# A decoder layer on one core: the last expert rows by half units, and the next batch's inputs loaded at another place

## The chip, the core and the metric

The kernel runs on one core of a Trainium2 chip. The metric is the time of one execution on the device in microseconds (us), smaller is better. The engines of the core work at the same time and wait for each other by semaphores: TensorE (PE; its weight loads are PEld), VectorE (DVE), ScalarE (ACT), GpSimd (POOL) and SyncE (SP, which here only issues DMA). Data moves between memory and the on-chip buffers by 16 DMA engines; requests come from SP (hardware queue q1) and from POOL (software queue q0).

## What is computed

One decoder layer on 8 sequences of 512 tokens with 512 features: causal self-attention with 16 heads, attention to 120 context tokens per sequence, and a feed-forward part that adds a gated MLP and a product-key expert layer. After each part the residual is added and the sum normalised. In the expert layer each token picks, for each of 4 heads, 8 of 8192 experts; an expert has a "down" row and an "up" row of 512 numbers:

```python
down = down_embed[indices]; up = up_embed[indices]        # 32 rows of each for every token
w = jnp.einsum('btd,bthkd->bthk', hidden_states, down)
w = jax.nn.silu(w) * jax.nn.softmax(scores, axis=-1)
experts_states = jnp.einsum('bthk,bthkd->btd', w, up)
mlp = jax.nn.silu(hidden_states @ Wg.T) * (hidden_states @ Wu.T) @ Wd.T
return mlp + experts_states
x = _layernorm(x + _L0_ffn_ref(x, ...))
```

All of it is in 32-bit floating point.

## The kernel before

The kernel goes through the 8 sequences ("batches") one after the other. A batch has four stages on PE: projections and self-attention; the cross-attention; the search for the experts' keys (`similarities`); and the MLP in 16 chunks, where `gate_up(k)` (L615, 16 matmul instructions) is followed by `down(k - 1)` (L626, 8 instructions). `down(k)` needs `hid`, which DVE writes in `hidden(k)` (L1198).

**Expert rows.** The 512 tokens are 4 tiles of 128, with 32 expert rows for each token, so a batch has 128 "rows", each a gather of 128 x 4 KB = 512 KB by one indirect DMA that POOL issues (`gather`, L1332). They land in `rowsG`, which has 16 slots. Eight rows make a unit (16 units, 4 to a tile), four rows make a half unit. The work for a half unit in its wide form is:

- `product(q, half)` on DVE (L1088): four down rows times the token's features, one instruction of 128 x 2048. It waits until its four rows have landed;
- `expert_sums` and `expert_silu` on ACT (L746, L755): four sums and the silu;
- `weigh_half` on DVE (L1105): times the softmax weight, into `gall`;
- four additions of weighted up rows into `y3` on DVE (`add_row`, L1129). After each second one `rows_used` goes up, and POOL may gather two more rows into those slots.

This work runs beside other stages by a table of steps. Units 0 to 8 run beside the MLP of their own batch (`MLP_STEPS`), the other 7 beside the attention of the next one (`PLACES`).

**The end.** The last batch has no next one. After the loop the rows of units 9 to 15 (56 rows) are handled otherwise: DVE makes a diagonal matrix of each row's weights (`diags`, L1308, 128 x 128, two units of buffers), and PE multiplies it with the up row into the accumulators of the MLP (L728, two instructions per row), counting `rows_used` after each second row. Ahead of that stands `add_mlp` (L1190), which takes the MLP's sums out of the accumulators once the last `down` is done. DVE's order there is written out: three products, `add_mlp`, and then per unit q: the two products of unit q + 1, `weigh_half` twice, eight diagonals. After unit 10, tiles 0 and 1 are normalised (`finish`). At the end come the last additions (L1314), `finish` for tiles 2 and 3, and POOL's stores (L1339).

**The inputs of the next batch.** SP issues every load in program order, and a wait on SP holds all that stands behind it. The weights come in 512 KB pieces (`load`, L289) into `ring`, which has 6 places. At the head of each batch SP loads `xT` (1 MB, L315), `xres` (1 MB, L317) and `ctxT` (240 KB, L320) and then the first six pieces. SP reaches that head as soon as it has issued the last MLP piece, which waits for `down_done` of chunk 12. So these three loads are issued while PE still works on the last MLP chunks of the batch before. On POOL, `add_bias` adds to `xres` at the head of its own batch, behind the gathers of the MLP stage.

Of the kernel before, what the change touches and what calls it, by code (L numbers as in the profile page):

```python
# [43 lines left out]
EH = 4  # L44
KEYS = 128
TOPK = 8
# [17 lines left out]
GATHERS = TT * SEL  # L64
EUNITS = TT * EH
AHEAD = 2
HALF = TOPK // 2
WIDE_STEPS = 2 * (HALF + 2)
NARROW_STEPS = 2 * TOPK + 2
NOW_UNITS = 9  # L70
WIDE = NOW_UNITS + 1
# [77 lines left out]
def at(b, per_batch, k):  # L149

    return b * per_batch + k


def earlier(b):

    return not (isinstance(b, int) and b == 0)


def decoder_layer(nc, x_tok, x_feat, ctx_feat, pieces, keys, table, rows, cols, consts, out, NB=B):
    with ExitStack() as ctx:  # L160
        def sb(name, shape, dt=F32):
            return ctx.enter_context(nc.sbuf_tensor(name, shape, dt))
# [4 lines left out]
        def sem(name):  # L167
# [24 lines left out]
        ctxT = sb("ctxT", [P, CC, LKV])  # L192
# [67 lines left out]
        x_in, xT_in, ctx_in = sem("x_in"), sem("xT_in"), sem("ctx_in")  # L260
# [4 lines left out]
        spread_done, oproj_done, xt_done, k2_done, v2_done, q2_done = (sem(n) for n in (  # L265
            "spread_done", "oproj_done", "xt_done", "k2_done", "v2_done", "q2_done"))
# [10 lines left out]
        dots_ready, rows_used, out_ready = sem("dots_ready"), sem("rows_used"), sem("out_ready")  # L277
# [7 lines left out]
        @block.sync  # L285
        def _(sp):
            def load(k):

                sp.dma_start(ring[:, k % RING, :], pieces[PIECE_AT[k]]).then_inc(w_in[k % RING], 16)  # L289

            def swap(b, i):

                sp.wait_ge(sined_ready, at(b, 2 * CC, i + 1))
                for odd in range(2):
                    sp.dma_start(swapped[1 - odd:P:2, i % 2, :], sined[odd:P:2, i % 2, :]).then_inc(swap_in[i % 2], 16)


            sp.dma_start(xT[:, :, :], x_feat[0]).then_inc(xT_in, 16)
            load(0)
            for dst, src in ((identf[:, :], consts[:, 0:128]), (rotate[:, :], consts[:, 128:256]),  # L300
                             (cos[:, :], consts[:, 256:768]), (sin[:, :], consts[:, 768:1280]),
                             (vp[:, 0:128], consts[:, 1280:1408]), (vp[:, 128:128 + LKV], consts[:, 1408:1408 + LKV]),
                             (iota8[:, :], consts[:, 1536:1544]),
                             (keysT[:, :, :, :].rearrange("p a m k -> p (a m k)"), keys),
                             (bo_all[:, :], rows[0:1, :].to_broadcast([P, D])),
                             (bo2_all[:, :], rows[1:2, :].to_broadcast([P, D])),
                             (bv2_all[:, :], rows[2:3, :].to_broadcast([P, D])),
                             (bcols[:, 0, :], cols[:, 0:CC]), (bcols[:, 1, :], cols[:, CC:2 * CC])):
                sp.dma_start(dst, src).then_inc(const_in, 16)

            def batch(b):

                if earlier(b):
                    sp.wait_ge(oproj_done, at(b, 2 * TT, 0))
                    sp.dma_start(xT[:, :, :], x_feat[b]).then_inc(xT_in, 16)  # L315
                    sp.wait_ge(y_ready, at(b, 2 * TT, 0))
                sp.dma_start(xres[:, :, :], x_tok[b]).then_inc(x_in, 16)  # L317
                if earlier(b):
                    sp.wait_ge(v2_done, at(b, 1, 0))
                sp.dma_start(ctxT[:, :, :], ctx_feat[b]).then_inc(ctx_in, 16)  # L320

                for k in range(RING):
                    if earlier(b) and k % 3 < 2:
                        sp.wait_ge(gu_done, at(b, CHUNKS, 2 * (k // 3) - 2))
                    if earlier(b) and k % 3 == 2:
                        sp.wait_ge(down_done, at(b, CHUNKS, 2 * (k // 3) - 2))
                    if earlier(b) or k > 0:
                        load(k)

                swap(b, 0)  # L330
                swap(b, 1)
                sp.wait_ge(proj_done, at(b, 12, 6))
                load(W_Q2[0])
                load(W_Q2[1])
                sp.wait_ge(proj_done, at(b, 12, 7))
                load(W_O[0])
                swap(b, 2)
                sp.wait_ge(proj_done, at(b, 12, 8))
                load(W_O[1])
                for i in range(3, 7):  # L340
                    swap(b, i)
                sp.wait_ge(proj_done, at(b, 12, 11))
                load(W_K2[0])
                swap(b, 7)
                sp.wait_ge(proj_done, at(b, 12, 12))
                load(W_K2[1])

                sp.wait_ge(oproj_done, at(b, 2 * TT, TT))
                load(W_V2[0])
                load(W_V2[1])  # L350
                sp.wait_ge(k2_done, at(b, 1, 1))
                load(W_FQ[0])
                load(W_FQ[1])
                sp.wait_ge(v2_done, at(b, 1, 1))
                load(W_MLP)
                load(W_MLP + 1)
                for h in range(2):
                    sp.wait_ge(q2_done, at(b, CC, 2 * h + 2))
                    load(W_O2[h])
                sp.wait_ge(oproj_done, at(b, 2 * TT, 2 * TT))  # L360
                load(W_MLP + 2)
                load(W_MLP + 3)
                for h in range(2):
                    sp.wait_ge(qf_done, at(b, CC, 2 * h + 2))
                    load(W_MLP + 4 + h)

                for g in range(2, CHUNKS // 2):
                    sp.wait_ge(gu_done, at(b, CHUNKS, 2 * g - 2))
                    load(W_MLP + 3 * g)
                    load(W_MLP + 3 * g + 1)  # L370
                    sp.wait_ge(down_done, at(b, CHUNKS, 2 * g - 2))
                    load(W_MLP + 3 * g + 2)

            batch(0)
            with sp.Fori(1, NB) as b:
                batch(b)
            for t in range(TT):
                sp.wait_ge(out_done[t], 16 * NB)

# [543 lines left out]
        def _(dve):  # L923
# [155 lines left out]
            def product(b, q, half):  # L1079


                t = q // EH
                first = (q * TOPK + half * HALF) % SLOTS
                for slot in range(first, first + HALF):
                    g = q * TOPK + half * HALF + slot - first
                    dve.wait_ge(row_in[slot], at(b, 16 * (GATHERS // SLOTS), 16 * (g // SLOTS + 1)))
                rows_ = rowsG[:, first:first + HALF, 0:D]
                v.tensor_tensor(rows_, rows_, bc(x2[:, t, :], 1, [P, HALF, D]), ALU.mult).then_inc(prod_ready, 1)  # L1088
# [11 lines left out]
            def weigh_half(b, q, half):  # L1100

                t, h = divmod(q, EH)
                part = slice(h * TOPK + half * HALF, h * TOPK + (half + 1) * HALF)
                dve.wait_ge(silu_ready, at(b, SILUS, 2 * q + half + 1))
                link(v.tensor_tensor(gall[:, t, part], act_out[:, t, part], soft[:, t, part], ALU.mult))  # L1105
# [64 lines left out]
            def finish(b, tiles):  # L1170

                for t in tiles:
                    norm_stats(y3[:, t, :], t - tiles[0])
                norm_scale(len(tiles))
                for t in tiles:
                    norm_apply(y3[:, t, :], y3[:, t, :], t - tiles[0]).then_inc(out_ready, 1)
# [113 lines left out]
            batch(0, True)  # L1290
            with dve.Fori(1, NB) as b:
                batch(b, False)
            for h in range(2 * NOW_UNITS + 1, 2 * NOW_UNITS + 4):
                product(NB - 1, h // 2, h % 2)
            add_mlp(NB - 1, NOW)
            finished = range(NOW_UNITS // EH)
            for q in range(NOW_UNITS, EUNITS):
                if WIDE <= q < EUNITS - 1:
                    for half in range(2):
                        product(NB - 1, q + 1, half)  # L1300
                for half in range(2):
                    if q > NOW_UNITS or half > 0:
                        weigh_half(NB - 1, q, half)
                if q >= NOW_UNITS + 2:
                    dve.wait_ge(rows_used, at(NB - 1, GATHERS // 2, (q - 1) * TOPK // 2))
                for e in range(TOPK):
                    column = q % EH * TOPK + e
                    v.tensor_scalar(diags[:, q % 2, e, :], identf[:, :], gall[:, q // EH, column:column + 1], None,  # L1308
                                    ALU.mult).then_inc(diag_ready, 1)
                if q == WIDE:  # L1310
                    finish(NB - 1, finished)
            for t in range(NOW_UNITS // EH, TT):
                dve.wait_ge(rows_used, at(NB - 1, GATHERS // 2, (t + 1) * SEL // 2))
                link(v.tensor_tensor(y3[:, t, :], y3[:, t, :], accs[t], ALU.add))  # L1314
# [121 lines left out]
```

## Time and profile before

| | us |
|---|---|
| runs (3): median, lowest to highest | 3384.15, 3383.05 to 3394.92 |
| the profiled execution's own time | 3385.38 |
| its span, first to last instruction | 3383.7 |
| MLP stage of one batch, first `gate_up` to the end of the last `down`, batches 0 to 6 | 185.8 to 190.3 |
| the same, batch 7 (no next batch) | 175.3 |
| from the end of that stage to the next batch's first key search | 209.0 to 210.8 |
| from the last `down` to the end | 157.8 |

The profile has one row per group of instructions: start and length in us from the start of the span, engine, line, operation, what it writes and reads, the number of instructions, and in brackets the idle time ahead of it with the engine or DMA that ended it. A "granted clock" of 1 is TensorE at 2.4 GHz, 0.5 at 1.2 GHz.

### The profile page before, as it was taken

How to read it: one execution, taken by the hardware profiler on the slowest of the kernel's cores; microseconds unless marked ns; L12 is line 12 of the kernel's file. 1: busy time of each engine (PE TensorE's matmuls, PEld its weight loads, DVE VectorE, ACT ScalarE, POOL GpSimd, SP SyncE). 2: the span in 40 equal slices, each digit the busy share in tenths (PEclk: the TensorE clock that was granted, in tenths of full speed). 3: DMA queues.
4: the chain of work that ended last, by engine and by line, in shares of the span. 5: the costliest groups of instructions: out<-in, count | busy, mean ns of one | idle time of the engine just before them, and what ended most of it. 6: DMA issues, size and time to landing. Idle time of an engine off the chain costs nothing.

```text
span 3383.7 us, 48121 instructions
## 1 busy us (share of the span) xinstructions
PE 2976.3 (88%) x14384; PEld 1571.2 (46%) x14384; DVE 2531.0 (75%) x5587; ACT 1481.8 (44%) x4630; POOL 1341.1 (40%) x1077
## 2 busy tenths in 40 slices
PE   8889988998989989899988999899988998989944
PEld 4554345543555445543455434554355543554411
DVE  3448777897778867788778878788777886878843
ACT  4534355343643435534454435533364333543421
POOL 1017622365215641166321763226621464215742
PEclk9989999999989999899998999999998999989976
DMA  4219965489546894379753896548944689437953
GB/s 148 77 61 353 345 215 162 175 307 369 174 130 258 311 335 160 101 296 352 247 181 108 352 348 225 164 156 310 371 166 145 247 312 339 163 100 294 321 186 143
DMA packets 222712, 779.16 MB, mean 230 GB/s; under 512 B 25680, under 2 KB 27088, under 8 KB 220368
## 3 DMA queue, kind: packets, MB, share of 16 engines
q0 software_dynamic: 158464, 562.11, 46.6%
q1 hardware_dynamic: 63952, 213.55, 17.2%
q8 instruction: 132, 2.16, 0.2%
q14 instruction: 164, 1.34, 0.1%
HBM read 733.61 MB, written 8.39 MB: 219 GB/s over the span
## 4 chain that ended last, share of the span: by engine, by line
PE 32%; DVE 28%; issue 14%; DMA 12%; ACT 8%; POOL 4%; SPq 0%; DVEq 0%; POOLq 0%; ACTq 0%
DMA rowsG<-table_dram,idx 10%; DVE y L1129 9%; PE S L411 5%; PE T L501 5%; ACT vp L804 5%; POOL rowsG L1332 4%; PE M L403 4%; DVE rowsG L1088 4%; PE T L403 3%; PE S L457 3%; ACT vp L795 2%; DVE top1i L1042 2%; DMA swapped<-sined 2%; PE O L516 2%; PE S L626 2%
## 5 line engine op out<-in xcount | busy, mean ns | idle before, releaser
L1332 POOL DMA_INDIRECT rowsG<-table_dram,idx x1024 | 1286.1, 1256 | 1343.7 <-DVE y L1129 736.4
L1129 DVE SCALAR_TENSOR_TENSOR y<-rowsG,gall,y 128x512 f32<-128x512 f32 x944 | 708.6, 751 | 22.5
L746 ACT ACTIVATE rowsG<-rowsG 128x512 f32<-128x512 f32 x688 | 424.2, 617 | 646.4 <-DVE rowsG L1088 646.3
L1088 DVE TENSOR_TENSOR rowsG<-rowsG,x 128x2048 f32<-128x2048 f32 x172 | 394.8, 2296 | 259.4 <-DMA rowsG<-table_dram,idx 221.2
L626 PE MATMUL S<-ring,qT 128*128 128x512 f32 x1024 | 481.9, 615 | 89.4 <-DVE qT L1198 89.3
L615 PE MATMUL T<-actT,ring 128*128 128x512 f32 x1024 | 450.7, 593 | 0.0
L501 PE MATMUL T<-identf,vp 128*128 128x128 f32 (+1 forms) x1792 | 289.8, 302 | 92.1 <-ACT vp L804 56.4
L626 PEld LDWEIGHTS S<-ring,qT 128*128 128x128 f32 x1024 | 195.9, 196 | 364.1 <-issue 239.8
L737 ACT ACTIVATE pT<-T 128x512 f32<-128x512 f32 (+3 forms) x512 | 264.2, 558 | 203.4 <-PE T L501 203.1
L615 PEld LDWEIGHTS T<-actT,ring 128*128 128x128 f32 x1024 | 193.9, 190 | 242.1 <-issue 241.1
L501 PEld LDWEIGHTS T<-identf,vp 128*128 128x128 f32 (+1 forms) x1792 | 218.9, 153 | 169.4 <-issue 135.1
L965 DVE TENSOR_REDUCE nmax<-S 128x2 f32<-128x1024 f32 (+3 forms) x256 | 199.1, 819 | 120.3 <-PE S L460 118.6
L795 ACT ACTIVATE vp<-S,nmax 128x256 f32<-128x256 f32 (+3 forms) x512 | 263.2, 536 | 38.0 <-DVE nmax L965 38.0
L615 PE MATMUL M<-actT,ring 128*128 128x512 f32 x512 | 230.2, 592 | 0.0
L615 PE MATMUL O<-actT,ring 128*128 128x512 f32 x512 | 230.2, 592 | 0.0
L1096 DVE CUSTOM_DVE_ANT_0 rowsG<-rowsG,x 128x512 f32<-128x512 f32 x336 | 217.0, 687 | 1.2 <-DVE gall L1105 1.2
L1339 POOL DMA_DIRECT2D out_dram<-y x32 | 18.5, 579 | 419.0 <-DVE y L1014 415.9
L804 ACT ACTIVATE vp<-S,nmax 128x120 f32<-128x120 f32 x512 | 176.0, 405 | 15.2 <-DVE nmax L971 15.2
L411 PE MATMUL S<-ring,xT 128*128 128x512 f32 x384 | 177.7, 617 | 0.0
L403 PE MATMUL M<-xT,ring 128*128 128x512 f32 x320 | 155.0, 608 | 5.6 <-issue 5.6
L403 PE MATMUL T<-actT,ring 128*128 128x128 f32 (+1 forms) x768 | 125.0, 316 | 34.2 <-ACT actT L737 27.9
L615 PEld LDWEIGHTS O<-actT,ring 128*128 128x128 f32 x512 | 97.3, 190 | 122.5 <-issue 122.5
(151 smaller groups left out, 3803.0 us busy)
## 6 DMA issues: line engine op xcount, KB each, us to landing
ring<-pieces_dram SPq DMA_DIRECT2D x336, 512.0 KB, 6.5
xres<-bo_all POOLq DMA_DIRECT2D x16, 1024.0 KB, 10.9
swapped<-sined SPq DMA_DIRECT2D x128, 128.0 KB, 2.7
rowsG<-table_dram,idx POOLq DMA_INDIRECT x1024, 7.1
xT<-x_feat_dram SPq DMA_DIRECT2D x8, 1024.0 KB, 9.5
xres<-x_tok_dram SPq DMA_DIRECT2D x8, 1024.0 KB, 12.8
out_dram<-y POOLq DMA_DIRECT2D x32, 256.0 KB, 2.5
ctxT<-ctx_feat_dram SPq DMA_DIRECT2D x8, 240.0 KB, 14.0
```

The source lines that it names most:

```text
L403: last = mm(dst[:, columns], lhsT=w[:, c, (j % 2) * P:(j % 2 + 1) * P], rhs=rhs[:, c, columns], start=(c == 0), stop=(c == CC - 1))
L411: last = mm(dst.rearrange("p (s f) -> p s f", s=2), lhsT=lhs[:, c, columns], rhs=w[:, c], start=(c == 0), stop=(c == CC - 1))
L501: last = nc.tensor.transpose(T[0:size, bank, dst:dst + P], prob[:, hh, k * size:(k + 1) * size], identf[:, :])
L615: last = mm(gu_banks[k % 2][side], lhsT=w[:, c, (k % 2) * P:(k % 2 + 1) * P], rhs=actT[:, c, :], start=(c == 0), stop=(c == CC - 1))
L626: last = mm(accs[t], lhsT=hid[k % 2][:, t * P:(t + 1) * P], rhs=w, start=(k == 0), stop=(k == CHUNKS - 1))
L737: return nc.scalar.activation(dst, src, ACT.Identity, bias=bias, scale=scale)
L746: last = nc.scalar.activation(row, row, ACT.Identity, accum_out=dots[:, t, h * TOPK + e:h * TOPK + e + 1])
L795: last = nc.scalar.activation(prob[:, hh, 0:width], S[:, hh, 0:width], ACT.Exp, bias=nmax[:, u % 2, hh:hh + 1], accum_out=rsum[:, g % 2, t ...
L804: last = nc.scalar.activation(prob[:, hh, t * LKV:(t + 1) * LKV], S[:, hh, t * LKV:(t + 1) * LKV], ACT.Exp, bias=nmax[:, u % 2, hh * TT + ...
L1088: v.tensor_tensor(rows_, rows_, bc(x2[:, t, :], 1, [P, HALF, D]), ALU.mult).then_inc(prod_ready, 1)
L1129: ins = v.scalar_tensor_tensor(out=y3[:, t, :], in0=rowsG[:, g % SLOTS, D:EROW], scalar=gall[:, t, column:column + 1], in1=base, op0=ALU.m ...
L1332: g.indirect_dma_start(out=rowsG[:, n % SLOTS, :], out_offset=None, in_=table, in_offset=bass.IndirectOffsetOnAxis(ap=idx[:, t, e:e + 1], ...
```

## The change

On SP a function `load_inputs(b)` takes over the three input loads. It is called for batch 0 ahead of everything, and inside `batch(b)` for batch b + 1, behind the two pieces that wait for `qf_done` (ahead of the MLP stage) and ahead of the MLP's later pieces. `ctxT` now stands ahead of `xres`. The last batch is written out a second time, without that call. At the end on DVE, the loop over units becomes a loop over half units, where a half's diagonals come ahead of the product of the half that stands two further.

```diff
-            def batch(b):
+            def load_inputs(b):
 
                 if earlier(b):
                     sp.wait_ge(oproj_done, at(b, 2 * TT, 0))
                     sp.dma_start(xT[:, :, :], x_feat[b]).then_inc(xT_in, 16)
+                    sp.wait_ge(v2_done, at(b, 1, 0))
+                sp.dma_start(ctxT[:, :, :], ctx_feat[b]).then_inc(ctx_in, 16)
+                if earlier(b):
                     sp.wait_ge(y_ready, at(b, 2 * TT, 0))
                 sp.dma_start(xres[:, :, :], x_tok[b]).then_inc(x_in, 16)
-                if earlier(b):
-                    sp.wait_ge(v2_done, at(b, 1, 0))
-                sp.dma_start(ctxT[:, :, :], ctx_feat[b]).then_inc(ctx_in, 16)
+
+            def batch(b, last):
...
                 for h in range(2):
                     sp.wait_ge(qf_done, at(b, CC, 2 * h + 2))
                     load(W_MLP + 4 + h)
+                if not last:
+                    load_inputs(b + 1)
...
-            for h in range(2 * NOW_UNITS + 1, 2 * NOW_UNITS + 4):
-                product(NB - 1, h // 2, h % 2)
+            product(NB - 1, NOW_UNITS, 1)
             add_mlp(NB - 1, NOW)
-            finished = range(NOW_UNITS // EH)
-            for q in range(NOW_UNITS, EUNITS):
-                if WIDE <= q < EUNITS - 1:
-                    for half in range(2):
-                        product(NB - 1, q + 1, half)
-                for half in range(2):
-                    if q > NOW_UNITS or half > 0:
-                        weigh_half(NB - 1, q, half)
-                if q >= NOW_UNITS + 2:
-                    dve.wait_ge(rows_used, at(NB - 1, GATHERS // 2, (q - 1) * TOPK // 2))
-                for e in range(TOPK):
+            for h in range(2 * NOW_UNITS, 2 * EUNITS):
+                q, half = divmod(h, 2)
+                if h > 2 * NOW_UNITS:
+                    weigh_half(NB - 1, q, half)
+                if h >= 2 * NOW_UNITS + 4:
+                    dve.wait_ge(rows_used, at(NB - 1, GATHERS // 2, (h - 3) * HALF // 2))
+                for e in range(half * HALF, (half + 1) * HALF):
...
-                if q == WIDE:
-                    finish(NB - 1, finished)
+                if h + 2 < 2 * EUNITS:
+                    product(NB - 1, q + 1, half)
+                if h == 2 * NOW_UNITS + 1:
+                    finish(NB - 1, range(NOW_UNITS // EH))
```

DVE behind the loop, before: the three products, `add_mlp` (`y`), the diagonals of unit 9 (`qT<-identf,gall`, 8), the products of unit 11, and the weights and diagonals of unit 10.

```order
L1088 TENSOR_TENSOR rowsG<-rowsG,x 128x4x512 x3
L1190 TENSOR_TENSOR y<-y,S 128x512 x3
L1190 TENSOR_TENSOR y<-x,S 128x512
L1105 TENSOR_TENSOR gall<-act_out,soft 128x4
L1308 TENSOR_SCALAR qT<-identf,gall 128x128 x8
L1088 TENSOR_TENSOR rowsG<-rowsG,x 128x4x512 x2
L1105 TENSOR_TENSOR gall<-act_out,soft 128x4 x2
L1308 TENSOR_SCALAR qT<-identf,gall 128x128 x8
```

The same place after the change (six lines are added ahead of these functions, so L1088 is now L1094, and so on), up to `finish`:

```order
L1094 TENSOR_TENSOR rowsG<-rowsG,x 128x4x512
L1196 TENSOR_TENSOR y<-y,S 128x512 x3
L1196 TENSOR_TENSOR y<-x,S 128x512
L1309 TENSOR_SCALAR qT<-identf,gall 128x128 x4
L1094 TENSOR_TENSOR rowsG<-rowsG,x 128x4x512
L1111 TENSOR_TENSOR gall<-act_out,soft 128x4
L1309 TENSOR_SCALAR qT<-identf,gall 128x128 x4
L1094 TENSOR_TENSOR rowsG<-rowsG,x 128x4x512
```

`add_mlp` has moved ahead of two of the three products, and each four diagonals stand ahead of the product of the half unit two further; after `finish` the pattern of weights, four diagonals, product repeats to the end.

SP, before: the head of a batch inside its loop, with the inputs between the last MLP piece of the batch before and the first six pieces.

```order
L375 ISA
L315 ISA
L315 DMA xT<-x_feat_dram 128x2048
L317 DMA xres<-x_tok_dram 128x2048
L320 ISA
L320 DMA ctxT<-ctx_feat_dram 128x480
L324 ISA
L289 DMA ring<-pieces_dram 128x1024 x6
```

SP after the change, from the piece that waits for the second `qf_done` pair on:

```order
L289 DMA ring<-pieces_dram 128x1024 x5
L314 REGISTER_ALU
L315 ISA
L315 DMA xT<-x_feat_dram 128x2048
L317 ISA
L317 DMA ctxT<-ctx_feat_dram 128x480
L320 DMA xres<-x_tok_dram 128x2048
L372 REGISTER_ALU
L289 DMA ring<-pieces_dram 128x1024 x3
```

The three inputs have moved ahead of 18 of the MLP's 24 pieces; the last of the five pieces in the first row is the MLP's sixth.

## Rows read from the trace of the kernel before

**Rows 1.** The page: the span.

```profile
span 3383.7 us, 48121 instructions
```

**Rows 2.** Busy time by engine behind the MLP: us, PE, PEld, DVE, ACT, POOL, PEclk, DMA share, GB/s.

```profile
3226.00:3384.00 158.00, 64.45 (x112) 26.42 (x112) 54.78 (x129) 34.13 (x113) 46.15 (x47) 0.69 0.44 154
```

**Rows 3.** Timeline of PE in the tail: start, us, engine, line, operation [idle before].

```profile
3218.92 7.03 PE L626 MATMUL S<-ring,qT 128*128 128x512 f32 x16
3240.49 9.20 PE L728 MATMUL S<-rowsG,qT 128*128 128x512 f32 x16 [14.54 <-DVE qT L1308]
...
3358.22 16.92 PE L728 MATMUL S<-rowsG,qT 128*128 128x512 f32 x32 [13.85 <-DVE qT L1308]
```

**Rows 4.** Timeline of DVE in the tail: ahead of add_mlp, and one round's end.

```profile
3235.14 2.29 DVE L1088 TENSOR_TENSOR rowsG<-rowsG,x 128x2048 f32<-128x2048 f32 x1 [5.33 <-DMA rowsG<-table_dram,idx]
...
3283.75 2.29 DVE L1088 TENSOR_TENSOR rowsG<-rowsG,x 128x2048 f32<-128x2048 f32 x1 [2.70 <-DMA rowsG<-table_dram,idx]
...
3286.35 1.66 DVE L1308 TENSOR_SCALAR qT<-identf,gall 128x128 f32<-128x128 f32 x8
```

**Rows 5.** Timeline of POOL, the first and last of one round's eight gathers.

```profile
3268.11 0.99 POOL L1332 DMA_INDIRECT rowsG<-table_dram,idx  x1 [12.94 <-PE S L728]
...
3277.42 0.99 POOL L1332 DMA_INDIRECT rowsG<-table_dram,idx  x1 [0.30 <-issue]
```

**Rows 6.** DMA issues of that round (3268 to 3285): median us to landing.

```profile
rowsG<-table_dram,idx POOLq DMA_INDIRECT x8, 6.2
```

**Rows 7.** The chain that ended last, one piece: a round's first matmuls.

```profile
3263.46 3.77 PE S L728 x4
```

**Rows 8.** Timelines of DVE and POOL in batch 7's MLP: a product beside a gather.

```profile
3208.38 2.29 DVE L1088 TENSOR_TENSOR rowsG<-rowsG,x 128x2048 f32<-128x2048 f32 x1
...
3208.68 2.85 POOL L1332 DMA_INDIRECT rowsG<-table_dram,idx  x1 [0.30 <-issue]
```

**Rows 9.** Timeline of PE: MLP stage of batches 0, 6 and 7, first and last group.

```profile
233.00 7.13 PE L615 MATMUL T<-actT,ring 128*128 128x512 f32 x16
...
415.24 3.60 PE L626 MATMUL S<-ring,qT 128*128 128x512 f32 x8
...
2647.61 7.13 PE L615 MATMUL T<-actT,ring 128*128 128x512 f32 x16
...
2833.67 3.60 PE L626 MATMUL S<-ring,qT 128*128 128x512 f32 x8
...
3050.63 7.13 PE L615 MATMUL T<-actT,ring 128*128 128x512 f32 x16
```

**Rows 10.** Timeline of SP in batch 2's MLP: an input load.

```profile
1174.89 0.34 SPq L315 DMA_DIRECT2D xT<-x_feat_dram  x1
```

**Rows 11.** Timeline of DVE behind that load (batch 2).

```profile
1192.47 2.29 DVE L1088 TENSOR_TENSOR rowsG<-rowsG,x 128x2048 f32<-128x2048 f32 x1 [7.85 <-DMA rowsG<-table_dram,idx]
```

**Rows 12.** The same place in batch 7, where no input is loaded.

```profile
3202.19 2.29 DVE L1088 TENSOR_TENSOR rowsG<-rowsG,x 128x2048 f32<-128x2048 f32 x1 [3.08 <-DMA rowsG<-table_dram,idx]
```

**Rows 13.** Gathers, median us to landing: 1183 to 1210 (batch 2), then 3186 to 3213 (batch 7).

```profile
rowsG<-table_dram,idx POOLq DMA_INDIRECT x15, 11.7
...
rowsG<-table_dram,idx POOLq DMA_INDIRECT x16, 6.3
```

**Rows 14.** DMA queues, 1020 to 1046 (batch 2, ahead of its gathers): packets, MB, share.

```profile
q1 hardware_dynamic: 288, 1.05, 14.4%
q0 software_dynamic: 320, 1.05, 10.0%
```

**Rows 15.** Timelines, batch 2: PE's last `project_fq` group, POOL's first gather.

```profile
1029.76 1.06 PE L403 MATMUL M<-actT,ring 128*128 128x128 f32 x8
...
1045.91 1.05 POOL L1332 DMA_INDIRECT rowsG<-table_dram,idx  x1 [9.33 <-DVE idx L1067]
```

**Rows 16.** Timelines of SP and PE, head of batch 7: its first pieces and their first use.

```profile
2791.62 46.00 SPq L289 DMA_DIRECT2D ring<-pieces_dram  x6
...
2825.18 8.65 PE L403 MATMUL T<-xT,ring 128*128 128x512 f32 x16 [2.87 <-issue]
```

More of the change, by code:

```diff
@@ L372, in batch @@
                     load(W_MLP + 3 * g + 2)
-            batch(0)
-            with sp.Fori(1, NB) as b:
-                batch(b)
+            load_inputs(0)
+            batch(0, False)
+            with sp.Fori(1, NB - 1) as b:
+                batch(b, False)
+            batch(NB - 1, True)
             for t in range(TT):
```

## The prediction

> **What bounds the kernel now.** I read the times first, then the page's span, then the busy times by stretch, and for the two places that the change touches the timelines of the engines and the issues of the DMA queues. The profiled execution took 3385.4 us, 1.7 more than its span [rows 1] and 1.2 more than the median of the three runs; the sum below is made against 3385.4. The two places are the 158 us behind the loop (the tail) and the end of each MLP stage.
>
> In the tail no engine is the bound: PE is busy for 64 of 158 us, DVE for 55, POOL for 46, the DMA engines for 44% [rows 2]. It is a chain in which each waits for the next. One round of it, for a unit of 8 rows, can be followed: PE starts at 3263.46 [rows 7]; POOL sees the first two rows freed and gathers at 3268.11, 4.65 later; the eighth gather starts 9.31 after that, at 3277.42, so one gather each 1.33 [rows 5]; a gather lands 6.2 after its issue [rows 6]; the second product starts at 3283.75 and the diagonals at 3286.35 [rows 4], and PE goes on. The round is 23 us, and the five rounds from 3240.49 to 3358.22 [rows 3] are 117.7, or 23.5 each. DVE's order makes it so: the diagonals of unit q stand behind the products of unit q + 1, and these wait for gathers that wait for PE's work on unit q - 1. PE needs 9.2 us for a unit [rows 3] and waits for the other 14.
>
> At the end of the MLP stage DVE waits for gathered rows, and PE for DVE. In batch 2 SP issues the input loads at 1174.89 [rows 10]; 18 us later a product has waited 7.85 us for its rows [rows 11], and `hid` stands behind it. In batch 7, which loads no inputs, the same product waited 3.08 [rows 12]. The gathers of these 27 us land after 11.7 us in batch 2 and after 6.3 in batch 7 [rows 13].
>
> **The tail, step by step.** (1) *The start.* `add_mlp` now stands behind one product instead of three. The last `down` ends at 3225.95 [rows 3], while the third product began at 3235.14 [rows 4] and took 2.2. PE's first diagonal product moves from 3240.5 to some 3.0 us behind the last `down` (four additions of 0.6, one diagonal), 3229.0: 11.5 us earlier. That is no gain by itself, since the gathers behind it set the pace; it moves the chain.
>
> (2) *The chain.* DVE's order is now: weights of half h, its four diagonals, the product of half h + 2. That product needs gathers that need PE to have used half h - 2; behind it stand the diagonals of h + 1. So one turn of the chain goes from PE on half h - 2 to PE on half h + 1: three halves, where a round before was two. A turn has: first rows used and seen by POOL, 4.65; three more gathers at 1.3, 3.9; landing 6.2; product 2.2; weights, first diagonal and start of PE, 0.7. That is 17.65. In the old tail no gather ran beside a product. In the new one each half's gathers meet one. What that costs shows in the MLP: a product from 3208.38 to 3210.67, and a gather issued at 3208.68 that took 2.85 instead of 0.99 [rows 8, 5]. A gather that is hit late loses less, down to nothing, so I take 1.0 per turn, between 0 and 1.9. A turn is then 18.65 us, 6.2 per half against 11.7 before.
>
> Beside that rule of the trace stands one of the Trainium skill. "SBUF — State Buffer", section "Who interferes with whom", says that DVE instructions in a two-port mode lock GpSimd out, but that a `tensor_tensor` did not stall a DMA in its probe, and infers that it takes the read side only. The product is such an instruction with both inputs on chip. The trace disagrees: the gather of 2.85 us ended 0.9 us after the product did, as if it had stood until then. By the page the 1.0 would be 0, and the sum 4 us smaller.
>
> (3) *The sum of the tail.* The last half is the fourteenth. Four turns take PE from half 1 (3229.0) to half 13: 74.6, at 3303.6. The last two halves, 8 rows, are half of the last 16 rows of before, which took 16.9 [rows 3]: 8.5, 3312.1. From PE's end at 3375.14 to the end of the span were 8.6 us (additions, `finish`, store) [rows 3, 1], and they remain: 3320.7, or 63 less. I take off 5: the five rounds of before averaged 0.5 more than the one I followed, `finish` of tiles 0 and 1 now stands between products while the first turn waits, and the last two sums on ACT have less cover. **Tail: -58.**
>
> Its bounds. *Upper:* POOL gathers its 40 rows without a pause from 3233.7, 40 x 1.3 = 52, lands at 3291 with 6.2 for the last, and product, sums, diagonals, four rows and the end follow (2.2 + 2.9 + 0.5 + 4.6 + 8.6): 3310, -74. *Lower:* PE is the bound at half speed. The granted clock averages 0.69 in the tail [rows 2], between its levels of 1.2 and 2.4 GHz; four instructions after a wait took 3.77, 0.94 each [rows 7], against 0.44 in the MLP [rows 3]. 56 rows of two instructions at 0.94 are 105, from 3229.0 to 3334, and 8.6: 3343, -41. Shorter pauses speak for a clock no worse than now.
>
> The half-unit loop adds no operations but waits, and the diagonals' waits for a free buffer look back four halves, which PE has done by then. Weights for a half wait for ACT, 2.9 us behind its product, which now stands a whole step (6 us) earlier: covered.
>
> **The input loads.** (4) *What goes from the end.* The three loads are 2.25 MB. They leave the stretch in which the gathers are late. Compare the stages: batch 0 takes from 233.00 to 418.84, 185.8; batch 6 from 2647.61 to 2837.27, 189.7; the mean of all seven is 188.5. Batch 7 takes from 3050.63 to 3225.95, 175.3 [rows 9, 3], and has 16 matmuls of the next batch less in between, which take 7.0 (as 16 do in rows 3): 182.3. So 6.1 per batch are lost where a next batch exists, 43 over seven: the upper bound. The next batch's first six weight pieces also load there, and stay. The wait that comes ahead of them is the product's, 7.85 against 3.08: 4.8 per batch, **-33** over seven.
>
> (5) *What comes to the start.* The loads now go out behind the last `qf_done`, in batch 2 at the end of the projection of 1029.76 [rows 15], so at 1031, where their other waits have been met. From 1020 to 1046 the DMA engines were busy for 24% of 26 us, with 1.05 MB of pieces taking 14.4% or 3.7 us [rows 14]. The 2.36 million bytes then need 8.4 us, and 6.3 were in use: done by about 1046, where the first gather is issued [rows 15]. I take 0; if this cover is gone, up to 8.4 us of DMA time per batch meet the gathers there, and could cost what step 4 gains. On SP the pieces queued behind the loads wait for chunk 1 of the MLP anyway.
>
> (6) *Given back later?* The saved time passes on if the next batch's first pieces are there. By the table the seven stages differ by 4.5 us, while the time from their end to the next key search differs by under 2, so most of a shift goes through. Bounds of this part: -43 and +10, the latter if step 5 fails while the weight pieces still crowd the end; -10 if only a third comes through.
>
> **Sum:** 3385.4 - 58 - 33 = **3294 us**.
>
> **Rivals.**
> *The input loads bring nothing* (chance 0.13): the gathers take whatever DMA time is left, and the first weight pieces and `add_bias` then crowd them instead. For it: DMA is near full through most of the stage. Against: batch 7's 3.08. 3385 - 58 = 3327.
> *Gathers land late in the tail too* (0.08): 11.7 instead of 6.2 [rows 13], as they overlap. A turn is 24.2, four are 97, the tail gains 41. Against: no other load runs there. 3311.
> *No blocking by products* (0.09), the rule that the page above would give: a turn of 17.65 and steadier gathers, -63. 3289.
> *The whole 6.1 comes back* (0.06): 3385 - 58 - 43 = 3284.
> *The change doesn't do what it says in the tail* (0.04): with 16 slots for four halves the gathers of a half still wait for PE so long that a turn stays at 23.5 for two halves; only the start's 11.5 remain. Against: POOL may gather after each second row. 3385 - 11 - 33 = 3341.
> *Slower than before* (0.02): the inputs starve behind the gathers. Batch 7's first pieces were issued at 2791.6 behind the inputs and used at 2825.2, after PE had waited 2.9 [rows 16]: 34 us. Chunk 4 needs its pieces four chunks of 10.3 (24 instructions of 0.43) behind the start of the MLP, some 45 after the inputs; if the inputs hang for 34 and two pieces behind them for 20 more, PE loses 9 or 10 per batch, and from 58 / 7 = 8.3 on that beats the tail's gain. At 10: 3385 - 58 + 70 = 3397. Against: no gather is out until 1046.
>
> **How the numbers follow.** The forecast of 3294 has 0.58. The range of 3273 to 3328 takes in the tail's -48 to -70 with the loads' -10 to -43, and the rivals of 3284, 3289, 3311 and 3327; it leaves out 3341, 3397 and the far ends. About 0.5% or 17 us is what a measurement here can tell from no change: faster 0.97, same 0.01, slower 0.02.
>
> **What would show it.** Tail: PE's first diagonal product 3 us after the last `down`; then a product each 6.2 us in place of pairs each 23.5; gathers of 2 us beside products; from the last `down` to the end about 100 us. Loads: `xT` issued just ahead of the first `gate_up`; the product at chunk 13 waits some 3 us in all batches; stages of about 183.7. Wrong would be a new wait of PE for `ring` in the MLP, a first gather that lands late, or products that still wait 13 us for their rows.

## The result, and the profile after

The changed kernel takes 3297.9 us (median of 4 runs, 3292.4 to 3306.5) beside 3383.6 of the kernel before: 0.9745 of it, with a 95% interval of 0.9727 to 0.9763. The forecast was 3294, with a range of 3273 to 3328. The profiled execution took 3298.5. Its span, and the busy times behind the MLP (us, PE, PEld, DVE, ACT, POOL, granted clock, DMA share, GB/s), which answer to [rows 1, 2]:

```profile
span 3296.7 us, 48088 instructions
```

```profile
3199.00:3297.00 98.00, 64.53 (x113) 26.10 (x112) 55.03 (x129) 33.96 (x111) 57.52 (x47) 0.79 0.72 248
```

The same work in 98 us instead of 158: PE and DVE are busy for as long as before, and the DMA engines are busy for 72% of it instead of 44%. POOL is busy for 57.5 us instead of 46, with the same 47 instructions. It is the one engine whose busy time grew, and the experiments follow that. TensorE's granted clock averages 0.79 instead of 0.69, but PE is busy for the same 64.5 us: what went is its waiting.

PE in the tail, to be read beside [rows 3] (start, us, engine, line, operation, in brackets the idle time before and what ended it):

```profile
3192.02 7.03 PE L632 MATMUL S<-ring,qT 128*128 128x512 f32 x16
3202.04 8.71 PE L734 MATMUL S<-rowsG,qT 128*128 128x512 f32 x16 [2.98 <-DVE qT L1309]
3215.02 5.37 PE L734 MATMUL S<-rowsG,qT 128*128 128x512 f32 x8 [4.28 <-DVE qT L1309]
...
3260.99 9.94 PE L734 MATMUL S<-rowsG,qT 128*128 128x512 f32 x16 [3.68 <-DVE qT L1309]
3274.98 13.21 PE L734 MATMUL S<-rowsG,qT 128*128 128x512 f32 x24 [4.05 <-DVE qT L1309]
```

The last `down` ends at 3199.05, the first diagonal product starts 2.98 later (14.54 in [rows 3]), and then PE pauses for some 4 us where it paused for 14. The tail, from the end of the last `down` to the end of the span, is 97.7 us instead of 157.8: 60 less. All that lies ahead of it is 26.9 less (3225.95 to 3199.05).

The inputs now go out ahead of the MLP. The DMA queues in batch 2 from 1020 to 1046, as in [rows 14]:

```profile
q1 hardware_dynamic: 720, 3.39, 38.7%
q0 software_dynamic: 481, 1.65, 18.1%
```

The hardware queue moved 3.39 MB there instead of 1.05, and both queues together took 57% of the 26 us instead of 24%. At the end of the stage the product and `down(13)` of batch 2 still wait, which answers to [rows 11], and the gathers of 1183 to 1210 land after 8.6 us instead of 11.7 [rows 13]:

```profile
1186.37 2.29 DVE L1094 TENSOR_TENSOR rowsG<-rowsG,x 128x2048 f32<-128x2048 f32 x1 [5.77 <-DMA rowsG<-table_dram,idx]
```

```profile
1192.71 6.42 PE L632 MATMUL S<-ring,qT 128*128 128x512 f32 x8 [3.80 <-DVE qT L1204]
```

```profile
rowsG<-table_dram,idx POOLq DMA_INDIRECT x17, 8.6
```

In batches 1 and 4 to 6 this wait of PE is gone; in batch 4 the same product waits 0.29 us instead of 8.04:

```profile
1982.61 2.35 DVE L1094 TENSOR_TENSOR rowsG<-rowsG,x 128x2048 f32<-128x2048 f32 x1 [0.29 <-DVE gall L1111]
```

The stages of batches 0 to 6 take 186.6, 185.0, 188.5, 186.4, 182.7, 185.1 and 183.4 us, 185.4 in the mean, where the mean was 188.5.

### The profile page after: what moved, and what is told of

It reads as the page before. It is cut to its first block, busy times and chain, and to the rows that moved or that the text cites. A ratio compares the mean times of both kernels' runs of the same rounds, so it can differ in the third digit from the quotient of the medians.

```text
span 3296.7 us, 48088 instructions
## 1 busy us (share of the span) xinstructions
PE 2968.7 (90%) x14384; PEld 1568.1 (48%) x14384; DVE 2531.0 (77%) x5587; ACT 1481.1 (45%) x4630; POOL 1372.4 (42%) x1077
## 4 chain that ended last, share of the span: by engine, by line
PE 35%; DVE 28%; issue 13%; DMA 11%; ACT 8%; POOL 4%; SPq 1%; DVEq 0%; POOLq 0%; ACTq 0%
DVE y L1135 8%; DMA rowsG<-table_dram,idx 8%; PE S L417 6%; PE T L507 5%; ACT vp L810 5%; PE M L409 4%; POOL rowsG L1335 4%; DVE rowsG L1094 4%; PE T L409 3%; PE S L632 3%; PE S L463 3%; DMA swapped<-sined 3%; ACT vp L801 2%; DVE top1i L1048 2%; PE O L522 2%
## 5 line engine op out<-in xcount | busy, mean ns | idle before, releaser
L1335 POOL DMA_INDIRECT rowsG<-table_dram,idx x1024 | 1317.3, 1286 | 1245.6 <-DVE y L1135 700.9
L1094 DVE TENSOR_TENSOR rowsG<-rowsG,x 128x2048 f32<-128x2048 f32 x172 | 394.7, 2295 | 184.2 <-DMA rowsG<-table_dram,idx 141.4
L743 ACT ACTIVATE actT<-S 128x512 f32<-128x512 f32 x56 | 32.5, 596 | 275.7 <-PE S L572 275.7
```

The lines of the kernel that those rows point to most:

```text
L743: return nc.scalar.activation(dst, src, ACT.Identity, bias=bias, scale=scale)
L1335: g.indirect_dma_start(out=rowsG[:, n % SLOTS, :], out_offset=None, in_=table, in_offset=bass.IndirectOffsetOnAxis(ap=idx[:, t, e:e + 1], ...
```

## The experiments

### The two parts apart

`tail_only` is the kernel before with the new tail; `inputs_only` is the changed kernel with the old tail.

> The tail by half units alone, the input loads where they were. If the two parts add up, as the traces of before and after read (tail 157.8 to 97.7 us, all else 26.9 less), this takes 3384 - 60 = 3324 (3319 to 3329), with the tail at 97 to 99 us and MLP stages of batches 0 to 6 of 186 to 190 as before. If the earlier loads are needed for the tail's gain, or the tail's gain was partly theirs, it takes 3335 or more.

Measured: 3329.4 us (ratio 0.9833, 0.9816 to 0.9849), 56 less than the kernel before beside it (3385.3). The tail of its trace is 98.4 us, and its seven stages are 188.7 in the mean, as before.

> The input loads at their new place alone, the tail as before. Additive: 3384 - 27 = 3357 (3350 to 3363), the tail at 157 to 159 us. If the stages only shifted by chance between executions, it is 3375 to 3384, with stages of 186 to 190.

Measured: 3356.5 us (0.9912, 0.9893 to 0.9931), 29 less. The tail is 154.2 us, 3.5 less than before, and the seven stages are 185.3 in the mean.

The parts are 56 and 29, together 85, and the change gained 86: they add up, and neither needs the other. The early loads show in the stages of every kernel that has them, with the same stage code: the mean of the seven is 185.4 and 184.2 in two executions of the changed kernel, 185.3 in this one, and 183.1 to 185.0 in the five others below that leave the weight loads as they are, against 188.5 and 188.7 without them.

### What in the tail is worth how much

`start_only` moves only `add_mlp` and the diagonals of unit 9 ahead; the loop is the old one, over whole units.

```diff
-            for h in range(2 * NOW_UNITS + 1, 2 * NOW_UNITS + 4):
-                product(NB - 1, h // 2, h % 2)
+            product(NB - 1, NOW_UNITS, 1)
             add_mlp(NB - 1, NOW)
...
+                if q == NOW_UNITS:
+                    for half in range(2):
+                        product(NB - 1, WIDE, half)
```

> The input loads at their new place and, in the tail, only add_mlp and the diagonals of unit 9 ahead of two of the three products; the loop over whole units as before. If the chain of three halves makes the gain, a round stays at 23 to 24 us and only the start comes earlier: 8 to 12 less than inputs_only, 3345 to 3349. If the early start were most of the gain (POOL never again idle behind it), 3310 to 3320. If the start is worth nothing since POOL still has gathers to issue, 3357.

Measured: 3341.8 us (0.9879, 0.9857 to 0.9901), 14.7 less than `inputs_only` on the same chip. The tail of the trace is 146.9 us, 7 less than `inputs_only` has and 11 less than before; the rest lies in the stages, which came out shorter in that execution (183.6). Its products in the tail (DVE):

```profile
3207.28 2.29 DVE L1094 TENSOR_TENSOR rowsG<-rowsG,x 128x2048 f32<-128x2048 f32 x1 [7.46 <-DMA rowsG<-table_dram,idx]
3212.35 2.29 DVE L1094 TENSOR_TENSOR rowsG<-rowsG,x 128x2048 f32<-128x2048 f32 x1 [2.77 <-DMA rowsG<-table_dram,idx]
...
3230.42 2.29 DVE L1094 TENSOR_TENSOR rowsG<-rowsG,x 128x2048 f32<-128x2048 f32 x1 [8.73 <-DMA rowsG<-table_dram,idx]
3236.67 2.29 DVE L1094 TENSOR_TENSOR rowsG<-rowsG,x 128x2048 f32<-128x2048 f32 x1 [3.95 <-DMA rowsG<-table_dram,idx]
...
3254.82 2.29 DVE L1094 TENSOR_TENSOR rowsG<-rowsG,x 128x2048 f32<-128x2048 f32 x1 [13.89 <-DMA rowsG<-table_dram,idx]
```

They still come in pairs, 23 to 24 us from pair to pair. So some 7 to 11 of the 60 us are the start, and the other 49 to 53 are the order by halves.

### What bounds the new tail

The products of the changed kernel (DVE) come every 6.9 us in this stretch, 41.4 for six halves:

```profile
3230.72 2.29 DVE L1094 TENSOR_TENSOR rowsG<-rowsG,x 128x2048 f32<-128x2048 f32 x1 [4.37 <-DMA rowsG<-table_dram,idx]
3236.56 2.29 DVE L1094 TENSOR_TENSOR rowsG<-rowsG,x 128x2048 f32<-128x2048 f32 x1 [2.56 <-DMA rowsG<-table_dram,idx]
...
3272.14 2.29 DVE L1094 TENSOR_TENSOR rowsG<-rowsG,x 128x2048 f32<-128x2048 f32 x1 [4.89 <-DMA rowsG<-table_dram,idx]
```

POOL beside them:

```profile
3219.20 2.01 POOL L1335 DMA_INDIRECT rowsG<-table_dram,idx  x1 [1.17 <-PE S L734]
...
3231.72 2.16 POOL L1335 DMA_INDIRECT rowsG<-table_dram,idx  x1 [0.30 <-issue]
3234.18 0.99 POOL L1335 DMA_INDIRECT rowsG<-table_dram,idx  x1 [0.31 <-issue]
3235.47 0.99 POOL L1335 DMA_INDIRECT rowsG<-table_dram,idx  x1 [0.30 <-issue]
3236.77 2.95 POOL L1335 DMA_INDIRECT rowsG<-table_dram,idx  x1 [0.30 <-issue]
3240.02 0.99 POOL L1335 DMA_INDIRECT rowsG<-table_dram,idx  x1 [0.30 <-issue]
...
3271.34 0.99 POOL L1335 DMA_INDIRECT rowsG<-table_dram,idx  x1 [0.30 <-issue]
```

A gather issued during a product takes 2 to 3 us and ends 0.9 us after the product does; the others take 0.99, one of them 1.09. And from 3219.20 on POOL never stands and waits for PE: the time ahead of each later gather is the 0.30 between two instructions. All of the tail's gathers in one row (shortest, median and longest ns; first and last start):

```profile
L1335 POOL DMA_INDIRECT rowsG<-table_dram,idx x40: 987/993/2947, 3206.5 to 3271.3; - x40
```

From first to last these are 64.8 us, with the one wait for PE at 3219.20 in it: 1.66 per gather, where 1.29 would do without the products. So POOL is the bound from there on.

`x2_psum` tests what makes the gathers long, by taking one of the product's two inputs out of the on-chip buffer. In the tail two banks of the accumulator memory (`O`, `M`) are free; ACT copies the features of tiles 2 and 3 there, and the products read them from there. The first piece of the edit is ACT's, the second DVE's.

```diff
+                if h == 2 * NOW_UNITS + 1:
+                    act.wait_ge(hid_ready, CHUNKS * NB)
+                    copy(O[:, :], x2[:, 2, :])
+                    copy(M[:, :], x2[:, 3, :]).then_inc(x2_kept, 1)
...
-                    product(NB - 1, q + 1, half)
+                    product(NB - 1, q + 1, half, {2: O[:, :], 3: M[:, :]})
```

> The changed kernel with one thing other: in the tail the products read the token's features from accumulator memory (two banks free by then, filled by ACT) instead of from the on-chip buffer that the gathered rows are in, so that only one of their two inputs lies there. If POOL is the bound of the new tail, because each product holds up a gather (1.66 us per gather in the tail instead of 1.30), the long gathers vanish, a half takes 5.2 to 6.0 us instead of 6.9, and the time is 6 to 12 us less: 3286 to 3292. If the latency from PE to PE over three halves is the bound, as the prediction put it, 1 to 4 less. If any DVE instruction of that length holds up POOL, gathers beside products still take 2 to 3 us and the time stays at 3298.

Measured: 3283.4 us (0.9695, 0.9677 to 0.9714). Products and POOL's gathers in its tail:

```profile
3222.91 2.29 DVE L1100 TENSOR_TENSOR rowsG<-rowsG,M 128x2048 f32<-128x2048 f32 x1 [7.84 <-DMA rowsG<-table_dram,idx]
...
3246.36 2.29 DVE L1100 TENSOR_TENSOR rowsG<-rowsG,M 128x2048 f32<-128x2048 f32 x1 [2.99 <-DMA rowsG<-table_dram,idx]
...
3263.45 2.29 DVE L1100 TENSOR_TENSOR rowsG<-rowsG,M 128x2048 f32<-128x2048 f32 x1 [2.86 <-DMA rowsG<-table_dram,idx]
```

```profile
3244.95 0.99 POOL L1343 DMA_INDIRECT rowsG<-table_dram,idx  x1 [0.31 <-issue]
3247.14 0.99 POOL L1343 DMA_INDIRECT rowsG<-table_dram,idx  x1 [1.20 <-PE S L735]
3248.43 0.99 POOL L1343 DMA_INDIRECT rowsG<-table_dram,idx  x1 [0.30 <-PE S L735]
...
L1343 POOL DMA_INDIRECT rowsG<-table_dram,idx x41: 984/990/1051, 3193.8 to 3256.2; - x41
```

The product takes the same 2.29 us, and a gather issued inside it at 3247.14 takes 0.99. No gather of this tail takes over 1.05 (last row). POOL now waits for PE again (1.20 us here, 2.02 at 3229.97). From 3222.91 to 3263.45 seven halves take 40.5 us: 5.8 each. PE starts on halves that stand three apart at these times (the halves between are left out):

```profile
3225.74 5.37 PE L735 MATMUL S<-rowsG,qT 128*128 128x512 f32 x8 [4.95 <-DVE qT L1315]
...
3242.86 5.37 PE L735 MATMUL S<-rowsG,qT 128*128 128x512 f32 x8 [2.20 <-DVE qT L1315]
...
3260.14 5.37 PE L735 MATMUL S<-rowsG,qT 128*128 128x512 f32 x8 [2.28 <-DVE qT L1315]
```

That is 17.1 and 17.3 us for a turn over three halves, so the chain from PE to PE is the bound now. The tail of the trace is 91.4 us instead of 97.7.

To compare the two kernels on one chip, both ran again.

> The changed kernel once more, on the same chip as the runs beside it, to compare them: 3292 to 3304 by what its runs so far gave; the tail 97 to 99 us.

Measured: 3297.2 us (0.9743, 0.9724 to 0.9762), the tail 95.1 us, the seven stages 184.2 in the mean.

> The kernel whose tail products read the tokens' features from accumulator memory, once more beside the changed kernel on the same chip. By the tail of its trace (91.4 us against 97.7) it is 6 us ahead, 3286 to 3296; if the 14 us by which its earlier runs were ahead are all its own, 3280 to 3285; the MLP stages of the two differ by chance from execution to execution by up to 8 us in sum.

Measured: 3285.3 us (0.9712, 0.9693 to 0.9730), the tail 91.4 us again, the stages 183.4. It is 12 us ahead of `after_again` by the medians. The tails of the traces differ by 4 to 6 us; the rest lies in the stages, whose code is the same in both. That is settled neither as chance nor as an effect.

`x2_finish` adds one thing to that: the normalisation of tiles 0 and 1, which held DVE for 5 us behind the second half, stands behind the second half from the end.

```diff
-                if h == 2 * NOW_UNITS + 1:
+                if h == 2 * EUNITS - 2:
                     finish(NB - 1, range(NOW_UNITS // EH))
```

> As x2_psum, with the normalisation of tiles 0 and 1 (5.2 us on DVE) moved from behind the second half to behind the second half from the end. If that block holds up the diagonals of unit 10 and with them POOL, which stood 6.1 us there, the tail is 2 to 4 us less, 87 to 90 us, and POOL's pause after the first eight gathers goes to 1 to 2. If it only moves the same 5 us to the end, where DVE then is late for the last half, the same 91 us or up to 3 more.

Measured: 3282.7 us (0.9700, 0.9680 to 0.9721), the tail 90.3 us. POOL's pause of 6.1 us behind the first eight gathers is gone (the longest later one is 2.3), as expected, but the tail fell by only 1.2. The last product ends 4.2 us earlier than in `x2_psum` (counted from the end of the last `down`), and then the last half's weights come 3.1 us later behind it, since the moved block holds DVE there. The times of the two kernels do not tell them apart.

### What the loads cost at their new place

`inputs_small` loads 8 of the 512 (or 120) columns of the inputs of batches 1 to 7.

```diff
-                    sp.dma_start(xT[:, :, :], x_feat[b]).then_inc(xT_in, 16)
+                    sp.dma_start(xT[:, :, 0:8], x_feat[b][:, :, 0:8]).then_inc(xT_in, 16)
```

> The changed kernel with the input loads of batches 1 to 7 cut to 8 columns of each 128-partition piece (it leaves out most of the loads, so those batches compute on other data). It measures what the 2.25 MB cost at their new place. If that cost is near 0, as predicted: 3292 to 3299, stages as in the changed kernel. If the loads still hold up the early gathers (8.4 us of DMA time per batch at most): up to 25 us less, 3270 to 3285, with shorter waits at the first chunks.

Measured: 3297.0 us (0.9728, 0.9706 to 0.9750), the stages 185.0 in the mean. Without nearly all of the bytes nothing is faster: at their new place the loads cost nothing that these runs can tell (the interval is some 7 us to either side).

### What still waits at the end of the stage

`pieces_late` requests the first two weight pieces of the next batch one chunk later.

```diff
                     if earlier(b) and k % 3 < 2:
-                        sp.wait_ge(gu_done, at(b, CHUNKS, 2 * (k // 3) - 2))
+                        sp.wait_ge(gu_done, at(b, CHUNKS, 2 * (k // 3) - 2 + (k < 2)))
```

> The changed kernel with the first two weight pieces of the next batch (1 MB) requested one chunk later, behind gate_up(14) instead of gate_up(13). If these two pieces are what still keeps down(13) waiting (2.4 to 3.9 us in batches 0 to 3), that wait goes to 1 us or less, stages of 182 to 184, and the time is 6 to 14 less: 3284 to 3292. If the pieces then come too late for the next batch's first projection (needed some 14 us later), PE waits there and the time stays or grows to 3310. If the waits come from the gathers themselves, no change: 3295 to 3300.

Measured: 3316.0 us (0.9797, 0.9780 to 0.9813), 18 more than the changed kernel. Two places of its PE timeline, the end of the stage in batch 3 and then in batch 2:

```profile
1590.30 3.63 PE L632 MATMUL S<-ring,qT 128*128 128x512 f32 x8
...
1604.26 6.43 PE L632 MATMUL S<-ring,qT 128*128 128x512 f32 x8 [3.47 <-DVE qT L1204]
```

```profile
1201.13 3.70 PE L632 MATMUL S<-ring,qT 128*128 128x512 f32 x8
1208.24 9.90 PE L409 MATMUL T<-xT,ring 128*128 128x512 f32 x16 [3.41 <-issue]
```

`down(13)` (1590.30) no longer waits, in any of the batches but 0 (0.55); in the changed kernel it waited in batches 0, 2 and 3 (2.4 to 3.8). In batches 0 and 3 to 6 `down(14)` waits instead (1.8 to 3.5 us). So the wait moved with the two pieces, to where there is less time.

In batch 2 the first projection of the next batch starts 3.4 late. Its weights are not the reason: the two pieces, issued at 1190.9 and 1191.3, landed 7.4 us later in the median, and no semaphore that the profile shows ends this pause. The projection then takes 9.9 us instead of 7.0. The granted clock, the third number from the end of this row, is 0.50 there, its level of 1.2 GHz, after PE had stood still for the 3.4 us:

```profile
1208.00:1213.00 5.00, 4.76 (x6) 2.19 (x7) 3.71 (x4) 1.46 (x5) 1.98 (x2) 0.50 1.02 407
```

`pieces_small` loads a sixteenth of the first six pieces of batches 1 to 7 (`ring[:, k % RING, 0:PIECE // 16]`).

> The changed kernel with the first six weight pieces of batches 1 to 7 cut to a sixteenth (it leaves out most of their loads, so these batches compute on other weights). If these 3 MB are what keeps the stages of batches 0 to 6 above the 182 that batch 7's stage stands for, stages fall from 185 to 181 to 183 and the time by 15 to 30: 3268 to 3283. If what is left comes from the gathers alone, no change: 3292 to 3304.

Measured: 3290.4 us (0.9730, 0.9711 to 0.9748), 7 less than `after_again`, where 14 to 29 were expected, and the two intervals overlap. `down(13)` now waits in no batch for more than 0.4 us; here it is in batch 2, right behind `gate_up(14)`:

```profile
1172.02 7.03 PE L621 MATMUL T<-actT,ring 128*128 128x512 f32 x16
1178.89 3.60 PE L632 MATMUL S<-ring,qT 128*128 128x512 f32 x8
```

The longest wait of the product at chunk 13 in these batches is 2.5 us, where it is 4.2 to 6.0 in each of the kernels that have the early loads and leave the pieces alone. So the pieces are what causes the long waits there. What it is worth is not shown: the stages, 182.9 in the mean, lie hardly below the 183.1 to 185.4 of those kernels, and a single stage scatters from 179 to 189 us in different batches. What keeps the stages at 183 stays open.

## Why the prediction was right, step by step

**The start** held. PE begins 3.0 us behind the last `down`, as worked out, and `start_only` puts 7 to 11 us on the early start alone.

**The chain** had the right mechanism and one term that was too small. A turn over three halves was put at 17.65 us without the products' effect on POOL, 5.88 per half; `x2_psum`, in which that effect is gone, gives 5.8 per half and turns of 17.1 and 17.3. For the effect I took 1.0 per turn. But it is not a delay on the chain that a late gather can dodge: POOL issues every gather one behind the other, each half's four meet one product, and POOL becomes the bound. Four gathers at 1.29 and 1.7 of standing still are 6.9 per half, or 20.7 per turn. There the term is 3.1 per turn instead of 1.0, outside my bounds of 0 to 1.9, since I bounded it by what one gather loses (2.85 against 0.99, [rows 8]) and not by what POOL loses in three halves. The four turns of my sum took 18.9, 18.5, 21.6 and 19.8, so over all of them the term is 2.0. My premise that no gather ran beside a product in the old tail holds for its five rounds; ahead of them one did (2.75 us, from 3227.93).

**The rule of the Trainium skill** that I set against it ("SBUF — State Buffer", "Who interferes with whom") is decided by `x2_psum`. What it reports of a probe, and infers from it, that a `tensor_tensor` does not hold up a DMA request of POOL, does not hold for the gathers here: 2 to 3 us beside a product against 0.99. Another sentence of the same section, that an instruction of DVE with two inputs in SBUF contends with a GpSimd instruction that reads SBUF, fits both kernels (SBUF is the on-chip buffer, GpSimd is POOL): with one input moved out, the same product at the same 2.29 us holds up nothing. The gather has its indices in SBUF; that reading them is what is held up, no run shows. I had weighed only the one sentence.

**The sum of the tail** was 58 less; 60 was measured, and 56 by `tail_only`. It came out in part by luck, because two errors cancel: from half 1 to half 13 PE took 79 us instead of 74.6 (from 3202.04 to 0.4 behind the start of the diagonals below), and the 5 that I had taken off for irregular rounds stood for about that.

```profile
3280.38 0.87 DVE L1309 TENSOR_SCALAR qT<-identf,gall 128x128 f32<-128x128 f32 x4
```

**The loads** were put at 33 less; the traces give 24.9 (`inputs_only`) to 26.9, the runs of `inputs_only` 29. I expected stages of 183.7; the kernels with the early loads and whole, timely pieces have means of 183.1 to 185.4, the changed kernel itself 185.4 and 184.2. I took batch 2's wait of 7.85 for all seven, and it is one of the two longest: this product waited 43.8 us in sum before, 6.3 per batch, and 16.8 and 9.1 in the two executions of the changed kernel, 27 and 35 less. The stages became shorter by only 22 and 30 in sum. Some 4 us of the difference are given back, where step 6 let most of a shift go through: PE pauses ahead of the next batch's first projection, 3.4 us in sum before and 7.0 and 7.9 after, as here behind batch 5 of the changed kernel. No semaphore that the profile shows ends this pause, and its cause stays open.

```profile
2397.60 3.65 PE L632 MATMUL S<-ring,qT 128*128 128x512 f32 x8
2404.06 7.13 PE L409 MATMUL T<-xT,ring 128*128 128x512 f32 x16 [2.81 <-issue]
```

One argument was wrong, too. I wrote that the wait at chunk 13 comes ahead of the next batch's first pieces, so that it would go with the inputs. SP's timeline of the kernel before has the first two pieces requested before that product:

```profile
1180.90 0.82 SPq L289 DMA_DIRECT2D ring<-pieces_dram  x2
```

That is 11.6 us ahead of the product at 1192.47 [rows 11]. So 1 MB of the 3.25 that crowded the gathers is still there, and the product waits 0.3 to 5.8 us where I expected some 3 in all batches; `pieces_late` and `pieces_small` show that the wait goes with these pieces.

**The new place** was put at 0, and `inputs_small` shows 0. The DMA time was as worked out: 24% and 8.4 of 26 us, together 57%, and 57% was measured.

**The rivals.** Loads that bring nothing: no (29). Late landings in the tail: no, 6.4 us in the median from 3230 to 3272 of the changed kernel:

```profile
rowsG<-table_dram,idx POOLq DMA_INDIRECT x26, 6.4
```

No blocking by products: the opposite, more of it. The whole 6.1 per batch: no, the stages became shorter by 3.1 and 4.3 in the two executions. A tail that stays serial: `start_only` shows what that looks like, and the changed kernel does not. Inputs that starve ahead of the MLP: no run shows it, and the 34 us that it reckoned with was the time to the first use; the two pieces issued at 2791.6 [rows 16] landed after 13.0 us in the median.

## What to carry to other kernels

A consumer that issues the next unit's wait ahead of the current unit's finished work makes a serial chain out of engines that are all half idle; put what is ready first, and count how many units one turn of the chain advances. Then look for the next bound in what now runs side by side for the first time: here the engine that issues the gathers, which in the rounds of the old tail never met a product. And a load belongs where the DMA engines are idle, not where its issuing queue happens to come by; moving it out of a crowded stretch was worth about half of its own DMA time (27 to 29 us over seven batches; it takes 8.4 in each), and moving a smaller one by a single chunk only moved the wait.

## What the runs showed of the hardware

The product, an elementwise instruction of DVE (128 x 2048, 32-bit) with both inputs in the on-chip buffer, stops POOL's indirect gathers: one issued beside it ends 0.9 us after it does (2 to 3 us instead of 0.99). With one input in accumulator memory the instruction takes as long (2.29 us) and stops nothing (1.05 us at most). I had seen the first in the trace of before, but not that a copy of 2 KB per partition and tile undoes it, for 4 to 6 us in a tail of 98.
